# Windowed attention in slots of four heads: two key tiles folded into one score tile by a predicated copy

**Trace summary.** How to read it: one execution, slowest core, us unless ns; L and a number is a source line. 1 busy time by engine, 2 the same in 40 slices (tenths; PEclk the granted TensorE clock), 3 DMA queues, 4 the chain that set the end, 5 groups by cost and what they waited for, 6 DMA issues and landing times.

```text
span 1609.2 us, 22340 instructions; the slowest of 8 cores (1587.2 to 1609.2 us)
## 1 busy us (share of the span) xinstructions
PE 1511.1 (94%) x7004; PEld 820.6 (51%) x7032; DVE 676.7 (42%) x1412; ACT 435.4 (27%) x1195; POOL 343.0 (21%) x276
## 2 busy tenths in 40 slices
PE   5999999999999999999999899999999999999983
PEld 3444444464444555555455555555555555555541
DVE  5424410400000111122121456777777777777763
ACT  2111110000300111011000244444445445555431
POOL 0000000000000000000000244445555555555521
PEclk9999999999999999999999788899999999999995
DMA  8332113342241034132221711222222222222100
GB/s 267 122 101 81 39 33 113 96 131 90 81 136 40 34 95 128 56 109 64 88 66 40 223 54 59 66 66 80 79 77 70 69 77 80 80 80 80 40 14 40
DMA packets 72947, 134.55 MB, mean 84 GB/s; under 512 B 5248, under 2 KB 46848, under 8 KB 71808
## 3 DMA queue, kind: packets, MB, share of 16 engines
q1 hardware_dynamic: 33280, 105.85, 21.6%
q10 hardware_dynamic: 39552, 27.27, 5.4%
HBM read 88.93 MB, written 44.17 MB: 83 GB/s over the span
## 4 chain that ended last, share of the span: by engine, by line
PE 80%; DVE 9%; issue 7%; ACT 2%; DVEq 0%; ACTq 0%; DMA 0%; POOLq 0%
PE pp L431 28%; PE pp L487 14%; PE pp L618 9%; PE pp L536 5%; PE pp L571 5%; PE pp L498 4%; PE pp L601 4%; PE pp L585 4%; PE pp L641 4%; DVE Sp L816 2%; DVE small L679 2%; DVE small L860 1%; PE pp L632 1%; DVE small L820 1%; PE pp L418 1%
## 5 line engine op out<-in xcount | busy, mean ns | idle before, releaser
L1116 POOL TENSOR_SCALAR Pb<-Pb,small 128x384 f32<-128x384 f32 (+2 forms) x256 | 305.6, 1205 | 1210.6 <-DVE small L830 1210.6
L1049 ACT ACTIVATE Pb<-Sp,small 128x384 f32<-128x384 f32 (+2 forms) x256 | 150.2, 588 | 347.0 <-DVE small L820 332.5
L431 PE MATMUL pp<-hfm,wqs 128*128 128x512 f32 x512 | 226.3, 601 | 6.4 <-ACT hfm L938 6.4
L946 ACT COPY stage<-pp 128x512 f32<-128x512 f32 x96 | 56.2, 585 | 612.9 <-PE pp L431 388.6
L431 PE MATMUL pp<-hfm,wks 128*128 128x512 f32 x512 | 220.4, 592 | 0.0
L762 DVE COPY gtmp<-pp 128x32 f32<-128x32 f32 x16 | 3.1, 191 | 408.1 <-PE pp L498 375.5
L431 PEld LDWEIGHTS pp<-hfm,wqs 128*128 128x128 f32 x512 | 97.8, 193 | 126.2 <-issue 126.2
L431 PEld LDWEIGHTS pp<-hfm,wks 128*128 128x128 f32 x512 | 97.1, 190 | 122.3 <-issue 122.3
L618 PE MATMUL pp<-woa,mix 128*128 128x512 f32 x256 | 143.6, 645 | 0.0
L816 DVE SCALAR_TENSOR_TENSOR Sp<-pp,masks 128x384 f32<-128x384 f32 (+2 forms) x256 | 124.1, 526 | 45.7 <-PE pp L571 44.7
L618 PE MATMUL pp<-wob,mix 128*128 128x512 f32 x256 | 141.0, 638 | 0.0
(11 more groups left out here) (94 smaller groups left out, 1282.8 us busy)
## 6 DMA issues: line engine op xcount, KB each, us to landing
xr<-x SPq DMA_DIRECT2D x16, 512.0 KB, 5.2
q_d<-stage ACTq DMA_DIRECT2D x32, 256.0 KB, 2.3
k_d<-stage ACTq DMA_DIRECT2D x32, 256.0 KB, 2.4
v_d<-stage ACTq DMA_DIRECT2D x32, 256.0 KB, 2.5
grb<-gr_d SPq DMA_DIRECT2D x16, 512.0 KB, 7.5
rem_d<-rst SPq DMA_DIRECT2D x32, 256.0 KB, 2.6
kring<-k_d SPq DMA_DIRECT2D x16, 512.0 KB, 4.6
vring<-v_d SPq DMA_DIRECT2D x16, 512.0 KB, 3.8
```

The source lines that it names most:

```text
L431: i = E.matmul(bank[:], w[:, m, k], hfm[:, tb, k], start=(k == 0), stop=(k == 7))
L1049: E.activation(Pb[H % 8][:, 0:n], Sp[P % 2][:, hi, 0:n], AF.Exp, bias=col(c_nm + H % 8), accum_out=col(c_l + H % 16)).then_inc(a_exp, 1)
L1116: E.tensor_scalar(Pb[H % 8][:, 0:n], Pb[H % 8][:, 0:n], col(c_r + H % 16), None, OP.mult).then_inc(g_sc, 1)
```

**Starting point.**

| what | value |
|---|---|
| median of 2 runs (range) | 1616.77 us (1610.62 to 1622.93) |
| the profiled execution: its time, span | 1610.74 us, 1609.2 us |
| busy in the span: PE, PEld, DVE, ACT, POOL | 94%, 51%, 42%, 27%, 21% |
| 1270 to 1360 us of the second pass, busy of 90 us: PE, DVE, ACT, POOL | 84.4, 69.3, 44.0, 47.9 us |
| granted TensorE clock, 900 to 1000 us / 1000 to 1090 us / 1090 to 1540 us | 0.81 / 0.87 / 1.00 |
| instructions in the span | 22340 |

**Task.**

```python
# per batch element; x [2048, 1024], 16 heads of 64, window W = 256
h = layernorm(x)
Q, K, V = h @ wq, h @ wk, h @ wv
# local: token i sees the keys j with i - 256 < j <= i (blocks of 256, mask)
sc = where(mask, Q @ K.T / 8, -inf);  local = softmax(sc) @ V
# remote: 64 pooled latents, 8 heads, softmax, @ r_out_w
out = sigmoid(Q . gate_local) * local + sigmoid(Q . gate_remote) * rem
x = x + layernorm(out @ w_out)
# ffn: quantized layernorm(x) times ternary weights, + bias
x = x + layernorm(ffn(layernorm(x)))
```

**Patch.** Each tile now takes four slots of four heads. All scores of a slot lie in four PSUM banks, one buffer deep. A predicated copy on VectorE writes the oldest keys' scores over the newest keys' where column > row, so that 256 columns per head instead of 384 go through maximum, exponential, scaling and transpose; there is no mask addition, and the factor 1/8 moved into the first pass's copy of Q. The shared probabilities are multiplied with the oldest values, and once more, with a lower triangle kept (VectorE), with the difference newest minus oldest values, which GpSimd forms once per tile. Transposes of a slot come one slot after its scores, in two pairs through one PSUM bank; values follow in that same slot. Output projection and ffn use one bank each, and the last layer norm falls one tile later. Eight remote products instead of four fall in the first tile of the second pass.

The added side of the core (removed lines are those of the listing above; "..." marks what is left out):

```diff
+            def scores(d):
+                t, q = divmod(d, ND)
+                if d:
+                    E.wait_ge(a_exp, 4 * d)
                 else:
                     E.wait_ge(a_ev, NGROUP)
+                    E.wait_ge(a_grT, NT)
+                if q == 0:
                     E.wait_ge(d_q[t % 2], 16 * (t // 2 + 1))
                     E.wait_ge(d_k[t % 4], 16 * (t // 4 + 1))
+                for pair in range(2):
+                    for s in range(max(0, 2 - t), 3):
+                        for hi in range(2):
+                            rows = slice(64 * hi, 64 * hi + 64)
+                            p = 2 * q + pair
+                            i = E.matmul(ppS[:, 2 * pair + hi, 128 * s:128 * (s + 1)],
+                                         q_ring[t % 2][rows, p], k_ring[(t - 2 + s) % 4][rows, p],
+                                         start=True, stop=True, tile_position=(64 * hi, 0))
+                            if s == 2:
+                                i.then_inc(p_sc, 1)
...
+            def transpose_p(d, pair):
+                t = d // ND
+                E.wait_ge(g_sc, 2 * d + pair + 1)
+                if d or pair:
+                    E.wait_ge(a_pt, 2 * d + pair)
+                else:
+                    E.wait_ge(v_ls, NT)
                 for hi in range(2):
+                    for s in range(0 if t else 1, 2):
+                        i = E.matmul(psum[4][:, 256 * hi + 128 * s:256 * hi + 128 * (s + 1)],
+                                     Pb[d % 2][:, 2 * pair + hi, 128 * s:128 * (s + 1)], ident[:],
                                      is_transpose=True, start=True, stop=True)
...
+            def values(d):
+                t, q = divmod(d, ND)
+                E.wait_ge(a_pt, 2 * d + 2)
+                if q == 0:
                     E.wait_ge(d_v[t % 4], 16 * (t // 4 + 1))
+                    if t >= 2:
+                        E.wait_ge(g_vd, t - 1)
+                if d == 0:
+                    E.wait_ge(a_lpT, NT)
+                elif d % 2 == 0:
+                    E.wait_ge(v_mix, d // 2)
+                for pair in range(2):
+                    p = 2 * q + pair
+                    if t >= 2:
+                        E.wait_ge(v_p2, 2 * (d - 2 * ND) + pair + 1)
+                    for term in range(max(0, 1 - t), 3 if t >= 2 else 2):
+                        for hi in range(2):
+                            v = (v_ring[(t - 1) % 4], v_ring[(t - 2 if t >= 2 else t) % 4],
+                                 v_diff[t % 2])[term]
+                            probs = P2[pair][:, hi] if term == 2 else PT[pair][:, hi, term]
+                            i = E.matmul(psum[5][64 * hi:64 * hi + 64,
+                                                 128 * (p % 4):128 * (p % 4) + 128],
+                                         v[:, 128 * p + 64 * hi:128 * p + 64 * hi + 64], probs,
+                                         start=(term == max(0, 1 - t)),
+                                         stop=(term == (2 if t >= 2 else 1)),
+                                         tile_position=(0, 64 * hi))
                 i.then_inc(p_pv, 1)
...
+            def out_proj(w, half, *ks):
+                for k in ks:
+                    if k == 0:
+                        E.wait_ge(v_mix, 2 * w + 1)
+                        if w or half:
+                            E.wait_ge(a_ao, 2 * w + half)
+                        else:
+                            E.wait_ge(d_wo, 32)
+                            E.wait_ge(v_rm, 32)
+                    if k == 4:
+                        E.wait_ge(v_mix, 2 * w + 2)
+                    wo = (wo_b if k >= 4 else wo_a)[:, k % 4, 512 * half:512 * (half + 1)]
+                    i = E.matmul(psum[6], mix[w % 2][:, k], wo, start=(k == 0), stop=(k == 7))
+                    if k == 7:
+                        i.then_inc(p_w, 1)
...
+            for d in range(ND * (NT + 3)):
+                t, q = divmod(d, ND)
                 w, e, f = t - 1, t - 2, t - 3
+                dense, first, second = 0 <= w < NT, 0 <= e < NT, 0 <= f
+                if d < NSLOT:
+                    scores(d)
+                if dense:
+                    out_proj(w, q // 2, *((0, 1), (4, 5), (0, 1), (5,))[q])
+                if 1 <= d <= NSLOT:
+                    transpose_p(d - 1, 0)
+                if t == 0:
+                    remote(6 + q // 2, 2 * (q % 2))
+                if dense:
+                    out_proj(w, q // 2, *((2, 3), (6, 7), (2, 3), (6,))[q])
+                if first and q == 3:
                     transpose_k(e, 0)
+                if 1 <= d <= NSLOT:
+                    transpose_p(d - 1, 1)
+                if t == 0:
+                    remote(6 + q // 2, 2 * (q % 2) + 1)
+                if dense and q >= 2:
+                    out_proj(w, 1, (4, 7)[q - 2])
+                if second and q < 2:
+                    ffn(f, q)
+                if first and q == 3:
+                    transpose_k(e, 1)
+                if 1 <= d <= NSLOT:
+                    values(d - 1)
...
+            def shift(d, pair):
+                t = d // ND
+                heads = ppS[:, 2 * pair:2 * pair + 2]
+                every = bass.AP(upper, 0, [[128, 128], [0, 2], [1, 128]])
+                oldest = heads[:, :, 0:128] if t >= 2 else bass.AP(sm, 88, [[128, 128], [0, 2],
+                                                                            [0, 128]])
+                E.wait_ge(p_sc, 4 * d + 2 * pair + 2)
+                chained(E.copy_predicated(heads[:, :, 256:384], every, oldest))
+                E.reduce_max(col(c_nm + 4 * (d % 2) + 2 * pair, 2),
+                             heads[:, :, 128 if t else 256:384], axis=AX, negate=True
                              ).then_inc(v_nm, 1)
+            def factor(d):
+                t, q = divmod(d, ND)
+                c = c_r + 4 * (d % 2)
+                E.wait_ge(a_exp, 4 * d + 4)
+                if d >= 2:
+                    E.wait_ge(g_sc, 2 * d - 2)
+                chained(E.reciprocal(col(c, 4), col(c_l + 4 * (d % 2), 4)))
+                E.tensor_tensor(col(c, 4), col(c, 4), gl_s[:, t, 4 * q:4 * q + 4], OP.mult
                                 ).then_inc(v_r, 1)
+            def newest(d, pair):
+                E.wait_ge(a_pt, 2 * d + pair + 1)
+                E.wait_ge(p_pv, d)
+                E.tensor_tensor(P2[pair][:], PT[pair][:, :, 1],
+                                bass.AP(lower, 0, [[128, 128], [0, 2], [1, 128]]), OP.mult
+                                ).then_inc(v_p2, 1)
...
+            for d in range(ND * (NT + 4)):
+                t, q = divmod(d, ND)
+                e, f, g = t - 2, t - 3, t - 4
+                first, second, third = 0 <= e < NT, 0 <= f < NT, 0 <= g < NT
+                if d % 2 and 3 <= d <= NSLOT + 1:
+                    mix_half((d - 3) // 2)
+                if d < NSLOT:
+                    shift(d, 0)
+                    shift(d, 1)
+                if q == 0 and first:
                     E.wait_ge(a_ao, 2 * e + 1)
                     bn(1, ao[e % 2], 0)
+                if q == 1 and third:
+                    E.wait_ge(a_rs4, g + 1)
+                    E.scalar_tensor_tensor(col(c_nb + 3), col(c_mv + 6), -1.0, col(c_rs + 3),
+                                           OP.mult, OP.mult).then_inc(v_nb4, 1)
+                if q == 1 and second:
+                    ffn_out(f, 0)
+                if q == 2 and second:
+                    ffn_out(f, 1)
+                if q == 3 and second:
+                    E.wait_ge(v_z, 2 * f + 2)
+                    bn(3, z[f % 2], 0)
+                if 2 * ND < d <= NSLOT:
+                    newest(d - 1, 0)
+                if d < NSLOT:
+                    factor(d)
+                if 2 * ND < d <= NSLOT:
+                    newest(d - 1, 1)
+                if q == 0 and first:
                     E.wait_ge(a_ao, 2 * e + 2)
                     chained(bn(1, ao[e % 2], 1))
                     aggregate(1).then_inc(v_var2, 1)
+                if q == 1 and first:
                     residual(e)
                     E.wait_ge(v_y1, e + 1)
+                    bn(2, y1[e % 3], 0)
+                    chained(bn(2, y1[e % 3], 1))
                     aggregate(2).then_inc(v_var3, 1)
+                if q == 2 and first:
                     E.wait_ge(v_var3, e + 1)
                     quantize(e)
+                if q == 3 and second:
+                    chained(bn(3, z[f % 2], 1))
                     aggregate(3).then_inc(v_var4, 1)
+                if t == 0:
+                    gate_remote(6 + q // 2, 2 * (q % 2))
+                    gate_remote(6 + q // 2, 2 * (q % 2) + 1)
...
+            def exps(d, pair):
+                n = 256 if d >= ND else 128
                 for hi in range(2):
+                    j = 2 * pair + hi
+                    E.wait_ge(v_nm, 2 * d + pair + 1)
+                    if d >= 2:
```

(194 more changed lines are left out.)

140 lines of the change are left out of this document (37 added, 103 removed).

**Outcome.** Slower: a run takes 1.4% more time than it did.

The changed kernel takes 1631.72 us (median of 14 runs) against 1611.81 us (13 runs). The ratio is 1.0141, 95% interval 1.0093 to 1.0188, so it is slower by 1.4%. The profiled execution took 1627.56 us, its span is 1626.0 us. The ratio is taken without the runs in which one die stayed clearly behind the other at a lower clock, so it is not the quotient of the two medians.

The account below looks back on a forecast made before the run. The prediction took TensorE to bound the second pass: some 40 to 54 us saved over 16 tiles, less 16 to 32 us of added stall, net about 26 to 30 us, giving 1587 us, range 1550 to 1628.

Parts of the forecast that it names:

- its two terms: Second pass, 16 tiles: TensorE work saved, some 40 to 54 us, and stall added, 16 to 32 us.
- TensorE bounds the pass and saves transposes and changeovers: Second pass: per four heads, 0.44 us saved on transposes and 0.2 to 0.4 us on changes between kinds of work.
- part is given back by one slot of lookahead, one bank for the transposes and a copy behind exponentials: Second pass: TensorE has less work in reserve when VectorE is late; 1 to 2 us more stall per tile.
- The forecast's strongest rival: Three of four slots: waits loop, 5 us more stall per tile, 1652 us; slower by over 2% had chance 0.12.
- the slowest core follows the others: Whole kernel: per-tile TensorE savings and stalls over 16 tiles were taken as its time; no size given for differences between cores.

Follow-up runs that it names:

- the densest kernel: Changed kernel with the value difference formed two slots later and, in a tile's last slot, copies ahead of exponentials and triangles ahead of the factor: 1541.11 us.

**Why the prediction was wrong.**

The prediction was 1587 us, within 1550 to 1628, from a saving on TensorE of 2.6 to 3.4 us per tile and 1 to 2 us per tile of added stall. Measured: 1631.72 us against 1611.81, a ratio of 1.0141. The sum itself was a little high: the middles of its two terms, 47 and 24 us over 16 tiles, leave 23 us and not the 26 to 30 that it took.

**The main cause.** Two things came together. First, the change does save TensorE work, and its own order of work gives nearly all of it back. On a core at full clock a tile takes 41.15 us where it took 41.55: TensorE's work for four heads fell from 8.50 to 7.51 us, 4.0 us per tile, but the stall grew from 2.6 to 4.9 us, and about 1.5 us more are lost because the clock falls to 1.2 GHz behind it (four transposes take 1.09 us for 0.44, two projection records 1.71 for 0.86). So these cores ended only 8 us sooner (1582 to 1585 us against 1587 to 1593), where 26 to 30 were forecast. Second, the slowest cores, which set the time, stood at 0.81 of the clock for longer: in the profiled executions they ended 42 us behind the cores at full clock, before the change 18 us. These 24 us less the 8 are the 17 us by which the profiled execution became slower (1610.74 to 1627.56 us).

The first part was shown by taking the stall away. With all the change's work kept, but the value difference formed two slots later and, in the last slot of a tile, the copies and triangles ahead of the exponentials and the factor, the kernel took 1541.11 us beside 1593.7 to 1596.8 us for the kernel before on the same chip. Its undisturbed cores ended at 1507 to 1515 us instead of 1583 to 1589. What sets off the 0.81 of the second part is not shown.

**That TensorE bounds the pass and saves transposes and changeovers.** Right, and under-sized: 4.0 us per tile against 2.6 to 3.4. The scores of four heads in one run took 1.54 us for 2 x 0.87, values 1.46 for 2 x 0.81, projection 3.63 for 3.82, transposes 0.88 for 1.32.

**That part is given back by one slot of lookahead, one bank for the transposes and a copy behind exponentials.** The mechanism was right, its size was not, and this is the first step that failed: 1 to 2 us per tile were allowed, 3.8 us were measured (2.3 of stall and 1.5 of clock). The forecast's strongest rival, waits that close into a loop in three of four slots and cost 5 us per tile, was near in size, but the two long waits stood in one slot of four, 13 times each in 13 tiles. Changing only the order in a tile's last slot took the changed kernel to 1546.24 us; cores at full clock ended some 45 us sooner. Two things were missing in the term. One is GpSimd's subtraction, put beside the quantization: the two steps that were 0.75 and 0.69 us became 1.77 and 1.42 us on the mean, up to 2.64 in the stretch read. Forming the difference two slots later gave them back (0.83 and 0.69 us), and cores at full clock ended at 1545 to 1560 us. The other is the half clock: the old kernel's stalls of up to 1.6 us left the clock at 1.00, so the price of one long stall could not be read from its rows. Four more maxima in the old kernel's quantization, which made its stall 6.5 us long, took it to 1690.81 us, with a clock of 0.50 just behind the stall; about 2.3 us per tile of that are more than the stall itself.

**That the slowest core follows the others.** This is the second step that failed. It was taken for granted, with no term of its own, though the kernel before already had two cores that ended 18 us behind. In the profiled execution of the changed kernel four cores stood at 0.81 of the clock for two stretches of about 160 us and a third one, before the change two cores for one. In every one of its 14 runs at least one pair of cores had a mean clock of 0.935 or less, against 0.965 to 0.969 on its cores without such stretches. On the chip of the experiments, though, the changed kernel took 1590.6 and 1590.8 us in two of four runs without any, beside 1593.7 to 1596.8 us for the old one. That these times lie close to the forecast's 1587 is luck: it was reckoned down from a time of the old kernel in which two cores had such a stretch. Whether the change makes the stretches more frequent stays open. The kernel with the longest stalls showed none, and the densest kernel had one, in the first pass, which the change hardly touches. So neither stalls nor denser work is shown as their cause.

**What to carry to other kernels.**

When work is regrouped into fewer, larger slots, price the longest single stall of the engine that bounds the pass and not only the sum of its waits: here several waits of up to 1.6 us cost their own length, one wait of 5 us also cost 1.5 us of half clock behind it, and already one of 2.3 us per tile took the mean clock to 0.98. Follow each in-order list at the place where the largest block of side work falls (here the quantization) and put the copies that release the bounding engine ahead of work that still waits. A subtraction given to an engine with time to spare is free only where it doesn't slow the neighbour that is late. And compare cores at the same clock before a change is judged: here it was 8 us ahead on those, and 17 us behind on the slowest.

**What was not expected of the hardware.**

- VectorE's in-place step on 128 x 1024 float32 took 2.64 us while GpSimd's subtraction of two such tiles ran, and 0.69 us without it. It began at 1306.34 us, inside the subtraction (1305.66 to 1308.43), and ended 0.55 us behind it, which fits a step that was held up until the subtraction ended, rather than one slowed in proportion. The Trainium skill, "SBUF — State Buffer", section "Who interferes with whom", says that VectorE's tensor_scalar, the operation of this step, can take the ports that it shares with GpSimd, and that whoever issues first then has them for the whole instruction while the other waits; these times agree.
- The two edits add up on cores at full clock: about 32 us for the subtraction, 45 for the order, and 75 for both (middle of the cores without a stretch: 1586.8 us, then 1554.7, 1542.0 and 1511.4).
- In the profiled executions the clock of 0.81 came in stretches of about 160 us on pairs of cores, with the other pair of the die at full clock, in both kernels and in either pass. In that of the kernel with both edits, one such stretch, in the first pass, put cores 6 and 7 some 25 us behind.
